# The softmax shift of each head sent earlier, as one transfer instead of three

### What does this kernel compute?

```python
x  = qkv                                   # (2, 1024, 256) float32
xn = layernorm(x)
q, k, v = heads(xn @ in_proj.T + in_proj_bias)            # 16 heads of 16
scores  = q @ k.T * SCALE + alibi[h] * (pos_k - pos_q)    # causal mask: -inf above the diagonal
attn    = maximum(softmax(scores), 1e-10)
s       = (attn @ v) @ out_w.T + out_b
r       = w_norm * rmsnorm(xn)
moe     = top-4-of-32 routed experts(r) + sigmoid(r @ w_shared_gate) * shared_expert(r)
g       = silu(xn + moe)
out     = x + s * g
```

### What does the change do?

In TensorE's list the transpose of unit k + 1's shift moves from behind the first pass's step 6 to behind the second pass's step 4; in VectorE's list the copy to CT moves from behind step 6's row maximum to behind step 5's. SyncE issues the store of the shift ahead of the four stores of the heads instead of behind them, and as one transfer of 24 rows of CT into three partitions instead of three transfers of 8 rows into one partition each. The counts of its semaphore follow.

```diff
@@ SyncE: phase
+                if exists(it, k + 1):
+                    store_shift(it, k + 1)
                 if exists(it, k - 1):
                     store_heads(it, k - 1)
-                if exists(it, k + 1):
-                    store_shift(it, k + 1)
@@ SyncE: store_shift
                 hold(sp, c_turned, unit(it, k, 1, 1))
                 rows = QS[k % SLOTS]
-                for a in range(3):
-                    sp.dma_start(rows[SHIFT + a:SHIFT + a + 1, :].rearrange("o (t q) -> o t q", q=P),
-                                 CT[NQ * a:NQ * a + NQ, :]).then_inc(c_rows_ready, 16)
+                sp.dma_start(rows[SHIFT:SHIFT + 3, :].rearrange("a (t q) -> a t q", q=P), CT[:, :])\
+                    .then_inc(c_rows_ready, 16)
@@ TensorE: pass2
                 if s == 0:
-                    pe.wait_ge(c_rows_ready, unit(it, k, 48, 48))
+                    pe.wait_ge(c_rows_ready, unit(it, k, 16, 16))
@@ TensorE: phase
                 second(4)
+                if exists(it, k + 1):
+                    c_transpose(it, k + 1)
                 first(5)
...
                 first(6)
-                if exists(it, k + 1):
-                    c_transpose(it, k + 1)
@@ VectorE: turn_shift
                 if k >= 1:
-                    dve.wait_ge(c_rows_ready, unit(it, k, 48))
+                    dve.wait_ge(c_rows_ready, unit(it, k, 16))
@@ VectorE: phase
                 first(5)
+                if exists(it, k + 1):
+                    turn_shift(it, k + 1)
                 if exists(it, w):
                     shared(it, w, SA)
                 second(4)
                 first(6)
-                if exists(it, k + 1):
-                    turn_shift(it, k + 1)
```

### What did one profiled run look like?

How to read it: one execution, slowest core, us unless ns; L and a number is a source line. 1 busy time by engine, 2 the same in 40 slices (tenths; PEclk the granted TensorE clock), 3 DMA queues, 4 the chain that set the end, 5 groups by cost and what they waited for, 6 DMA issues and landing times.

```text
span 644.2 us, 17716 instructions
## 1 busy us (share of the span) xinstructions
PE 575.7 (89%) x4728; PEld 398.1 (62%) x4728; DVE 481.1 (75%) x1070; ACT 447.3 (69%) x1049; POOL 259.0 (40%) x632
## 2 busy tenths in 40 slices
PE   1699559688989998999999999999999999999776
PEld 1694228475656666666676676666666766766354
DVE  6997964568686867786888788688867887886347
ACT  2322564458777877797888888788978888887440
POOL 8640000225453444444544453554444444533300
PEclk9759869789997999899999999999999999999798
DMA  8991256453353335343544454344335443420474
GB/s 254 171 256 53 99 169 196 119 135 68 85 102 85 86 86 107 84 89 86 107 96 95 94 112 94 84 96 99 90 86 108 94 111 84 75 59 13 138 249 157
DMA packets 90034, 72.01 MB, mean 112 GB/s; under 512 B 35666, under 2 KB 80404, under 8 KB 90004
## 3 DMA queue, kind: packets, MB, share of 16 engines
q1 hardware_dynamic: 81956, 60.91, 36.2%
q0 software_dynamic: 8048, 10.75, 10.7%
HBM read 48.34 MB, written 23.07 MB: 111 GB/s over the span
## 4 chain that ended last, share of the span: by engine, by line
PE 48%; SPq 23%; DVE 9%; DMA 8%; issue 7%; ACT 3%; POOL 1%; ACTq 0%; POOLq 0%; DVEq 0%
SPq L486 10%; PE PSB L765 6%; PE PSB L862 6%; PE PSB L870 5%; PE PSB L739 5%; PE PSB L827 5%; PE PSB L836 4%; SPq L574 3%; SPq L582 3%; DMA STACKS<-CT 3%; PE PSB L784 3%; PE PSB L761 3%; PE PSB L892 2%; PE PSB L787 2%; PE PSB L735 2%
## 5 line engine op out<-in xcount | busy, mean ns | idle before, releaser
L1322 DVE TENSOR_REDUCE NEGM<-PSB 128x1 f32<-128x1024 f32 (+7 forms) x256 | 191.3, 755 | 93.0 <-PE PSB L739 88.1
L1051 ACT ACTIVATE PB<-PSB 128x128 f32<-128x128 f32 (+7 forms) x256 | 167.0, 654 | 49.8 <-PE PSB L765 47.6
L1042 ACT ACTIVATE PSB<-PSB,NEGM 128x1024 f32<-128x1024 f32 (+7 forms) x256 | 184.7, 722 | 7.4 <-DVE NEGM L1322 6.8
L1328 DVE TENSOR_SCALAR PB<-PB 128x128 f32<-128x128 f32 (+7 forms) x256 | 115.3, 470 | 31.3 <-ACT PB L1051 28.0
L765 PE MATMUL PSB<-STACKS 111*128 111x512 bf16 (+3 forms) x384 | 105.6, 330 | 0.0
L739 PE MATMUL PSB<-STACKS 111*128 111x512 bf16 (+3 forms) x384 | 103.9, 334 | 0.0
L784 PE MATMUL PSB<-PB,VH 128*32 128x256 f32 x640 | 70.9, 398 | 0.2 <-DVE PB L1328 0.2
L761 PE MATMUL PSB<-MK,IDB 128*128 128x128 bf16 x256 | 58.1, 227 | 11.2 <-DMA STACKS<-CT 7.1
L862 PE MATMUL PSB<-XFH,SWH 128*128 128x256 f32 x176 | 65.8, 374 | 0.0
L1638 POOL DMA_INDIRECT moe_rows<-YE,IDX x32 | 53.6, 1674 | 26.6 <-issue 25.6
L787 PE MATMUL PSB<-PB,VH 128*32 128x128 f32 x1024 | 57.0, 280 | 2.3 <-DVE PB L1328 1.5
(11 more groups left out here) (184 smaller groups left out, 1051.5 us busy)
## 6 DMA issues: line engine op xcount, KB each, us to landing
STACKS<-q_parts SPq DMA_DIRECT2D x192, 32.0 KB
STACKS<-k_parts SPq DMA_DIRECT2D x192, 32.0 KB
WGU<-in_L_ffn_w_gate_dram SPq DMA_DIRECT2D x32, 176.0 KB, 2.4
WGU<-in_L_ffn_w_up_dram SPq DMA_DIRECT2D x32, 112.0 KB, 2.6
WDS<-in_L_ffn_w_down_dram SPq DMA_DIRECT2D x32, 112.0 KB, 2.5
q_parts<-PB SPq DMA_DIRECT2D x8, 384.0 KB, 2.6
XN<-in_L_attn_qkv_dram SPq DMA_DIRECT2D x4, 512.0 KB, 5.6
moe_rows<-XN SPq DMA_DIRECT2D x1, 2048.0 KB, 8.7
```

The lines of the kernel that those rows point to most:

```text
L1042: act.activation(sc, sc, ACT.Exp, bias=NEGM[:, par, i:i + 1], accum_out=LSUM[:, par, i:i + 1]).then_inc(exp1_done, 1)
L1051: act.activation(PB[:, k % 2, prob_offset(s):prob_offset(s) + (s + 1) * P], psf[:, base:base + (s + 1) * P], ACT.Exp).then_inc(exp2_done, 1)
L1322: dve.tensor_reduce(NEGM[:, par, i:i + 1], psf[:, base:base + (i + 1) * P], AX_X, ALU.max, negate=True).then_inc(max_ready, 1)
L1328: dve.tensor_scalar(p, p, FLOOR, 0.0, ALU.subtract, ALU.max).then_inc(clamp_done, 1)
```

### How fast was the old version?

| what | value |
|---|---|
| time, median of 3 runs | 639.37 us (638.32 to 640.13) |
| profiled execution: its own time, and its span | 645.81 us, 644.2 us |
| PE busy | 575.7 us, 89% |
| DVE busy | 481.1 us, 75% |
| ACT busy | 447.3 us, 69% |
| POOL busy | 259.0 us, 40% |
| chain that ended last: PE, SPq, DMA | 48%, 23%, 8% |
| of it, DMA STACKS<-CT | 3% |
| of it, SPq L574 (store of the shift) and SPq L582 (store of the heads) | 3% and 3% |

### What was expected?

The prediction took TensorE to bound the loop where the change acts, with SyncE the chain in 8 waiting phases. It summed 639.4 - 7.1 (waits gone) + 4 (early transpose's stalls) = 636.3 us, range 630.5 to 642.

### Did it help?

Run time went down by 1.2%.

The changed kernel takes 633.85 us (median of 4 runs, 633.35 to 633.98) against 639.75 us (median of 4) before; the ratio is 0.9875, with a 95% interval of 0.983 to 0.992. A second comparison gave 633.33 us against 643.3, a ratio of 0.9854 (0.9809 to 0.9899). It is faster, within the range, and by more than the 3.1 us that were forecast: 5.9 us by the medians, 8.0 us by the ratio (0.0125 x 639.75), and 10.0 us by the medians of the second comparison.

A forecast was written before the change was run, and what follows sets the result against it.

The forecast's parts named there:

- which wait would go: TensorE before the second pass's first step, waiting for the shift to land in 8 phases: all 7.1 us goes.
- 2.8 us earlier: Shift's landing in such a phase: 314.4 instead of 317.2, which exceeds the longest wait of 2.2 us.
- 7.1 us for the waits: Gain term: TensorE's waits for the shift in 8 phases, 2.2 us at most, counted as the time saved.
- 4 us of cost on TensorE: Early transpose waits for VectorE to free the bank: 0.15 us in some 26 of 32 phases, about 4 us.
- the strongest way to the other side: Early transpose stalls TensorE 0.35 us in each of 32 phases, 11 us against 7.1, giving 643 us; slower had chance 0.16.
- the second term: The about 4 us added for TensorE standing still at the early transpose.

### Why was the prediction right, and where its sum was not?

**The main cause.** The kernel became faster because SyncE issues two transfers fewer per phase: the shift's store takes 0.82 us instead of 2.05 us of its time. Before, SyncE's round of issues took 14.35 us without a pause, against a mean of 14.56 us for TensorE's phases. With so little slack, 0.2 us in the round that was read and some 0.5 us of waiting per phase between 200 and 560 us, SyncE was slow to work off a delay once it had one, and the shift, last in its round, reached TensorE late in turn after turn. Merging the three transfers, and nothing else, gave a ratio of 0.9857 and, in a second comparison, 0.9845, as much as the whole change (0.9875 and 0.9854). Filling the time again with two spare transfers behind the merged one undid it (0.9982, interval 0.9941 to 1.0024), although the shift itself stood no later in its round; TensorE waited 6.0 us for it again, and SyncE's issues held 48% of the chain. These two fill SyncE slightly more than the two that were saved, with a round of 14.55 us against 14.35. The spare transfers bring 4 KB of traffic each phase as well as their issues; against the loads of 384 KB and more per phase I take the issues for the cause, but the two weren't separated.

**Right: which wait would go.** I said that in eight phases TensorE waits for the shift, 7.1 us in all, that SyncE's issues set when it lands, and that all of it goes. It went: no such row is left, and SyncE's share of the chain fell from 23% to 2%.

**Half right: how.** I worked it out within one phase: four stores of the heads out of the way, two issues saved, 2.8 us earlier, more than the longest wait of 2.2 us. What counted most was SyncE's total over many phases. The order alone lets the shift overtake 1.9 us of stores, but leaves SyncE as full: 637.5 us, ratio 0.9937, half of the gain. The whole change with SyncE filled up again gave the same, 0.994. The earlier transpose and copy brought nothing: alone 0.9979, with 1 inside the interval.

**Mis-sized: 7.1 us for the waits.** The time lost in those phases was more than TensorE's idle time. In the trace of before, the fourth phase of the first turn took 18.92 us instead of 13.97. SyncE's timeline and TensorE's, there:

```profile
184.59 1.80 SPq L511 DMA_DIRECT2D WDS<-in_L_ffn_w_down_dram  x1
186.73 1.92 SPq L582 DMA_DIRECT2D att_rows<-OEV  x4
188.77 2.07 SPq L574 DMA_DIRECT2D STACKS<-CT  x3
...
193.40 0.23 PE L761 MATMUL PSB<-MK,IDB 128*128 128x128 bf16 x1 [2.19 <-DMA STACKS<-CT]
```

One issue took 1.80 us, where the same line takes 0.56 in the phase of 300 us, and the shift was late by that much more. Four stretches of the same trace (their bounds and length, then PE, PEld, DVE, ACT, POOL busy, then PE's granted clock, DMA share, GB/s):

```profile
188.00:192.00 4.00, 3.20 (x53) 1.91 (x50) 3.78 (x7) 2.86 (x7) 2.14 (x3) 1.00 0.43 64
192.00:196.00 4.00, 2.60 (x8) 1.26 (x9) 0.62 (x1) 0.51 (x3) 0.96 (x5) 0.73 0.54 107
196.00:200.00 4.00, 4.00 (x23) 1.87 (x22) 1.32 (x2) 3.07 (x7) 1.58 (x8) 0.50 0.39 82
200.00:204.00 4.00, 4.00 (x33) 3.70 (x32) 3.92 (x10) 3.49 (x9) 3.00 (x4) 0.92 0.72 147
```

After 2.19 us of waiting the granted clock was 0.50, the lower of its two levels (1.2 of 2.4 GHz), until 200 us and a little beyond. So a phase with a wait of 2.19 us lost 4.95 us. The clock isn't the whole of it: in the phase at 313 us a wait of 0.55 us went with a loss of 1.07 us (15.04 against 13.97) while the granted clock stayed at 1.00, and what added the rest there is open:

```profile
317.26 0.23 PE L761 MATMUL PSB<-MK,IDB 128*128 128x128 bf16 x1 [0.55 <-DMA STACKS<-CT]
```

```profile
311.00:327.00 16.00, 15.08 (x144) 10.75 (x144) 13.03 (x28) 13.34 (x33) 8.07 (x20) 1.00 0.57 112
```

The fourth phases of this trace lost 11.2 us in all. The traced execution was 6 us longer than the median of the first comparison, so a usual run loses less; between the medians the gain was 5.9 us there and 10.0 us in the second comparison.

**Wrong: 4 us of cost on TensorE.** I had the early transpose wait in 26 phases for VectorE to free the bank, 0.15 us each. It costs nothing: with transpose and copy moved and the store as it was, the kernel took 641.6 us beside 643.2, and an undisturbed turn of four phases is 58.2 us with and without. I read TensorE as free for the transpose when the next step's first matmul started, at 308.64. The timeline of the changed kernel:

```profile
312.87 0.47 DVE L1374 TENSOR_SCALAR OEV<-PSB,UL 128x256 f32<-128x256 f32 x1
...
313.04 0.44 PE L764 MATMUL PSB<-STACKS 111*128 111x128 bf16 x2
...
313.46 0.09 PEld L805 LDWEIGHTS PSB<-IDB,C 128*24 128x24 bf16 x1 [0.31 <-issue]
313.49 0.22 PE L805 MATMUL PSB<-IDB,C 128*24 128x128 bf16 x1
```

The bank is free at 313.34, and the matmuls ahead of the transpose run until 313.48. Only the weight load comes late (0.31 us of idle time, which the profile puts down to nothing that it shows), under cover of work, and the transpose's matmul follows without a gap. This cover is thin: with the transpose one step earlier TensorE waits 12.3 us for the bank and the kernel takes 645.1 us, 11 us more than the changed kernel. So the strongest way to the other side that I named, a stall of 0.35 us in every phase and 643 us, exists, one place further up the list.

The forecast of 636.3 us had the direction, since both errors went the same way: too little for the waits and a cost that wasn't there. Without the second term the sum would have been 632.3 us.

The Trainium skill, "DMA: Bandwidth & Descriptors", section "Issuing engines are not separate DMA queues", says that the time on the sequencer to initiate a DMA "is usually small relative to the DMA itself". Here it wasn't: one issue of the shift took 0.64 us of SyncE (the median of 96), beside 1.69 us from the last issue to its landing where no accumulating store ran with it, and the three took 2.05 us.

### What carries over to other kernels?

Add up one round of the issuing engine without its pauses and set it beside the mean phase of the engine that bounds the kernel. Where they were within a few per cent, as here, saving two issues in the round brought more (a ratio of 0.9857) than an earlier place for the one that is late (0.9937). A wait's row needn't be its cost: here 5.9 us of waits in the fourth phases (2.19, 1.93, 0.55, 0.35 and 0.91) went with 11.2 us lost in them, part of it by a lower clock behind the longest wait, while 12.3 us of waits for the bank cost 11 to 13 us. Before counting a stall of a weight load, see whether matmuls still run beside it.

### What did the runs show of the hardware that was not expected?

- One transfer of 24 rows of 256 bytes from 24 partitions costs 0.82 us of SyncE's time, three of 8 rows 2.05 us, and a load of 32 KB into 16 partitions some 0.35 us.
- The shift's last part landed 1.69 us after its issue when GpSimd's accumulating store of 256 KB was held back, and as early in two phases of the kernel before without that store (1.69 and 1.68). It landed 2.82 to 3.72 us after it in the five long fourth phases (at 190, 253, 313, 431 and 490 us), where that store was issued within 1.2 us of it.
- Single issues on SyncE take 1.0 to 1.8 us instead of 0.3 to 0.6 at a few places; between 120 and 620 us all of them lie before 230 us in the traces of the kernel before, the changed one and the merging alone (184.59 before, with 1.80 us; 185.57 after, with 1.12; 199.49 with the merging alone, with 1.50). What delays them stays open.
